# Norm factors from a table, and the one-hots of the edge sums on ScalarE

## The diff under test

The squares of keys and queries are now taken on ScalarE in the first projection, out of the tile that holds them; VectorE reduces them there and makes all factors at the end of that stage, in a table that the two passes of the mixing read. The temperature is loaded there too. In the key pass, the copy of the plain head into the features moves to ScalarE, and each tile's feature product comes right behind its values, the last one of a group included. In the edge sums the one-hots move from VectorE to ScalarE, as |lane - index| and then relu(1 - distance), with the function that the first attention used already.

```diff
+                def measure(n, u):
+                    dv.wait_ge(squared, n + 1)
+                    dv.tensor_reduce(norm2[:, bass.ds(n, 1), :, :], square[:, u:u + 1, :, :].rearrange("p o w (h d) -> p o w h d", h=H0),
+                                     AX, ALU.add).then_inc(norm2_ready, 1)
...
-                        after(dv, kept, n - BEHIND[j] + 1)
+                        after(dv, squared, n - BEHIND[j] + 1)
                         for c in range(CH):
                             dv.wait_ge(projected, CH * n + c + 1)
                             dv.tensor_tensor(outs[:, u, c * 512:(c + 1) * 512], pM[u][c][:, :],
                                              bias[:, c * 512:(c + 1) * 512], ALU.add).then_inc(outs_ready, 1)
+                        if real(n, 1):
+                            measure(n - 1, (j - 1) % GT % 2)
                         if j == 1 and not last:
                             norm(g + 1)
...
+                measure(NT - 1, (GT - 1) % 2)
+                dv.wait_ge(norm2_ready, NT)
+                dv.tensor_scalar(norm2[:, :, 0, :], norm2[:, :, 0, :], 1e-24, ROOT4 ** -2, ALU.max, ALU.mult)
+                dv.tensor_scalar(norm2[:, :, 1, :], norm2[:, :, 1, :], ROOT4 ** 2, 1e-24, ALU.mult, ALU.max).then_inc(clamped, 1)
+                dv.wait_ge(rooted, 1)
+                dv.reciprocal(k.factor[:, :, :, :], root[:, :, :, :]).then_inc(factored, 1)
+                dv.wait_ge(factored, 1)
+                dv.scalar_tensor_tensor(out=k.factor[:, :, 1, :], in0=k.factor[:, :, 1, :], scalar=ROOT4 ** 2,
+                                        in1=spread(temper[:, :], 1, NT), op0=ALU.mult, op1=ALU.mult)
...
                         ac.wait_ge(outs_ready, CH * n + 2)
-                        ac.copy(k.node[:, bass.ds(n, 1), :], outs[:, u:u + 1, 512:768]).then_inc(kept, 1)
+                        ac.copy(k.node[:, bass.ds(n, 1), :], outs[:, u:u + 1, 512:768])
+                        ac.wait_ge(outs_ready, CH * n + CH)
+                        after(ac, norm2_ready, n - BEHIND[j] + 1)
+                        ac.activation(square[:, u, :, :], outs[:, u, 768:W].rearrange("p (w c) -> p w c", w=3)[:, 0:3:2, :],
+                                      ACT.Square).then_inc(squared, 1)
                 loop(ac, NG, group)
+                ac.wait_ge(clamped, 1)
+                ac.activation(root[:, :, :, :], norm2[:, :, :, :], ACT.Sqrt).then_inc(rooted, 1)
...
+def edge_near(ac, b, u, k, t, s):
+
+
+    after(ac, s.hot_ready, b)
     for m in range(BATCH):
-        ins = dv.tensor_scalar(t.hot[:, u % DEEP, m, :], k.lane[:, :], k.rel[:, bass.ds(b * BATCH + m, 1)], None, ALU.is_equal)
-    ins.then_inc(s.hot_ready, 1)
+        ins = ac.activation(t.distance[:, m, :], k.lane[:, :], ACT.Abs, bias=k.rel[:, bass.ds(b * BATCH + m, 1)], scale=-1.0)
+    ins.then_inc(s.distance_ready, 1)
+    ac.wait_ge(s.distance_ready, b + 1)
+    after(ac, s.summed, b - DEEP + 1)
+    ac.activation(t.hot[:, u % DEEP, :, :], t.distance[:, :, :], ACT.Relu, bias=k.ones[:, 0:1], scale=-1.0).then_inc(s.hot_ready, 1)
...
-def feature_norms(dv, g, part, square, norm2, s):
-
-    dv.tensor_tensor(square[:, :, :], part, part, ALU.mult).then_inc(s.squared, 1)
-    dv.wait_ge(s.squared, g + 1)
-    dv.tensor_reduce(norm2[:, :, :], square[:, :, :].rearrange("p t (h d) -> p t h d", h=H0), AX, ALU.add).then_inc(s.norm2_ready, 1)
-    dv.wait_ge(s.norm2_ready, g + 1)
...
+            @block.scalar
+            def _(ac):
                 def group(g):
-                    pool.wait_ge(clamped, g + 1)
-                    pool.tensor_tensor(factor[:, :, :], norm2[:, :, :], k.power[:, 0:GT * H0].rearrange("p (t h) -> p t h", t=GT),
-                                       ALU.pow).then_inc(factor_ready, 1)
-                loop(pool, NG, group)
+                    for j in range(GT):
+                        n, u = g * GT + j, BUF3[j]
+                        ac.wait_ge(s.doubled, g + 1)
+                        after(ac, summed, n - BEHIND3[j] + 1)
+                        ac.copy(phi[:, u, :, SHIFTS * D0:FEAT - 1], double[:, j, :, 0:D0]).then_inc(line_ready, 1)
+                loop(ac, NG, group)
...
                     keys = kv[:, 0, :, :]
                     dv.wait_ge(kv_in, 32 * (g + 1))
-                    feature_norms(dv, g, keys, square, norm2, s)
-
-                    dv.tensor_scalar(norm2[:, :, :], norm2[:, :, :], 1e-24, ROOT4 ** -2, ALU.max, ALU.mult).then_inc(clamped, 1)
-                    if real(g, 1):
-                        feature(g * GT - 1, GT - 1)
-                    dv.wait_ge(factor_ready, g + 1)
 
                     after(dv, phi_ready, g * GT)
-                    feature_double(dv, g, keys, factor, double, s)
+                    after(dv, line_ready, g * GT)
+                    feature_double(dv, g, keys, k.factor[:, bass.ds(g * GT, GT), 0, :], double, s)
                     for j in range(GT):
                         n, u = g * GT + j, BUF3[j]
 
                         after(dv, summed, n - BEHIND3[j] + 1)
                         dv.tensor_scalar(vals[:, u, :, 0:1], spread(k.share[:, bass.ds(n, 1)], 1, H0), 1.0, None, ALU.mult)
                         dv.tensor_scalar(vals[:, u, :, 1:VW], kv[:, 1, j, :].rearrange("p (h d) -> p h d", h=H0),
-                                         k.share[:, bass.ds(n, 1)], None, ALU.mult)
-                        dv.tensor_copy(phi[:, u, :, SHIFTS * D0:FEAT - 1], double[:, j, :, 0:D0]).then_inc(vals_ready, 1)
-                        if j < GT - 1:
-                            feature(n, j)
+                                         k.share[:, bass.ds(n, 1)], None, ALU.mult).then_inc(vals_ready, 1)
+                        feature(n, j)
                 loop(dv, NG, group)
-                feature(NT - 1, GT - 1)
...
                     queries = q[:, 0, :, :]
                     dv.wait_ge(q_in, 16 * (g + 1))
-                    feature_norms(dv, g, queries, square, norm2, s)
-
-                    dv.tensor_scalar(norm2[:, :, :], norm2[:, :, :], ROOT4 ** 2, 1e-24, ALU.mult, ALU.max).then_inc(clamped, 1)
                     if real(g, 1):
                         divide(g * GT - 2, GT - 2)
-                    dv.wait_ge(factor_ready, g + 1)
-                    dv.scalar_tensor_tensor(out=scaled[:, :, :], in0=factor[:, :, :], scalar=ROOT4 ** 2, in1=spread(temper[:, :], 1, GT),
-                                            op0=ALU.mult, op1=ALU.mult).then_inc(tempered, 1)
-                    dv.wait_ge(tempered, g + 1)
                     after(dv, phi_ready, g * GT)
-                    feature_double(dv, g, queries, scaled, double, s)
+                    feature_double(dv, g, queries, k.factor[:, bass.ds(g * GT, GT), 1, :], double, s)
...
                 def slot(b, u, i, windows):
+                    pe.wait_ge(s.hot_ready, b + 1)
                     pe.wait_ge(s.weights_ready, b + 1)
                     edge_sum(pe, b, u, t, s, W)
...
             @block.scalar
             def _(ac):
+                edge_near(ac, 0, 0, k, t, s)
+
                 def slot(b, u, i, windows):
 
                     after(ac, s.summed, b - 1)
                     ac.copy(t.weighted[:, u % 2, :, C:W], k.odds[:, bass.ds(b * BATCH, BATCH), 0:H]).then_inc(s.weights_ready, 1)
+                    edge_near(ac, b + 1, u + 1, k, t, s)
                     mix.scalar(ac, i, u)
                 edge_loop(ac, slot, until=NT)
 
             @block.vector
             def _(dv):
                 mix.vector_start(dv)
-                edge_hot(dv, 0, 0, k, t, s, s.summed)
 
                 def slot(b, u, i, windows):
-                    edge_hot(dv, b + 1, u + 1, k, t, s, s.summed)
```

More of the change, by code:

```diff
@@ L356, in project_first @@
         outs = sb("outs", [P, 2, W])
+        square = sb("square", [P, 2, 2, C])
+        norm2 = sb("norm2", [P, NT, 2, H0])
+        root = sb("root", [P, NT, 2, H0])
+        temper = sb("temper", [P, H0])
         pT = [ps(f"pT{i}", [P, 512]) for i in range(2)]
         pM = [[ps(f"pM{i}{c}", [P, 512]) for c in range(CH)] for i in range(2)]
-        loaded, kept, xT_psum, xT_ready = sem("loaded"), sem("kept"), sem("xT_psum"), sem("xT_ready")
+        loaded, xT_psum, xT_ready = sem("loaded"), sem("xT_psum"), sem("xT_ready")
         projected, outs_ready, xn_kept = sem("projected"), sem("outs_ready"), sem("xn_kept")
+        squared, norm2_ready, clamped, rooted, factored = sem("squared"), sem("norm2_ready"), sem("clamped"), sem("rooted"), sem("factored")
         stored = [sem("stored0"), sem("stored1")]
@@ L369, in _ @@
                 sp.dma_start(bias[:, :], a["b_first"].partition_broadcast(P)).then_inc(loaded, 16)
+                sp.dma_start(temper[:, :], a["temperature"].partition_broadcast(P)).then_inc(loaded, 16)
                 def group(g):
@@ L387, in _ @@
             def _(dv):
-                dv.wait_ge(loaded, 48)
+                dv.wait_ge(loaded, 64)
+                def measure(n, u):
+                    dv.wait_ge(squared, n + 1)
```

(59 more changed lines are left out.)

## What the kernel has to compute

```python
xn = _layernorm(x, axis=-1)
x = x + _L0_gnn_ref(xn, src, dst, ...) + _L0_mix_ref(xn[None], ...)[0]
...
xn = _layernorm(x, axis=-1)
x = x + _L1_gnn_ref(xn, ..., src, dst) + _L1_mix_ref(xn[None], ...)[0]
...
def _L0_mix_ref(x, Wqkv, bqkv, Wproj, bproj, temperature):
    # 8 heads of D = 32
    def _normalize(t):
        n = jnp.linalg.norm(t, axis=-1, keepdims=True)
        return t / jnp.maximum(n, EPS)
    q = q * scale
    qn = _normalize(q) * (scale * temperature)
    kn = _normalize(k) * scale
    kv_mod = jnp.einsum('bhni,bhnj,bhne->bhije', kn, kn, vN)
    kv = jnp.einsum('bhnd,bhne->bhde', kn, vN)
    y = A * jnp.einsum('bhni,bhnj,bhije->bhne', qn, qn, kv_mod) + scale ** 2 * Bc * jnp.einsum('bhnd,bhde->bhne', qn, kv) + ...
...
def _L1_gnn_ref(h, W1, a1, W2, a2, src, dst):
    # twice: softmax of edge scores by destination, then
    m = jax.ops.segment_sum(alpha[:, :, None] * z[src], dst, num_segments=n)
```

## The kernel as it stood

| what | value |
|---|---|
| median of three executions | 4928.79 us |
| profiled execution, its span | 4916.86 us, 4915.2 us |
| busy share of PE, DVE, ACT, POOL | 70%, 52%, 23%, 34% |
| first projection, 50 to 200 us | PE busy 139.75 us, DVE 66.56, ACT 27.57, granted clock 0.98 |
| key pass, 840 to 1095 us | PE busy 134.36 us, DVE 166.97, ACT 0.00, POOL 52.40, granted clock 0.78 |
| query pass, 1095 to 1600 us | PE busy 441.43 us, DVE 203.44, ACT 174.43, POOL 43.68, granted clock 0.94 |
| first sums, 2822 to 3430 us | PE busy 361.88 us, DVE 401.68, ACT 54.22, POOL 415.77, granted clock 0.79 |
| second sums, 3790 to 4385 us | PE busy 368.13 us, DVE 309.17, ACT 28.25, POOL 441.11, granted clock 0.70 |
| one-hots of the sums on DVE (L482) | x904, 202.8 us busy, 281 ns median of one |
| one-hots of the first attention on ACT | distance 389 ns x456, one-hot 722 ns x114 (medians) |

### One profiled run, no edit

How to read it: one execution, slowest core, us unless ns; L and a number is a source line. 1 busy time by engine, 2 the same in 40 slices (tenths; PEclk the granted TensorE clock), 3 DMA queues, 4 the chain that set the end, 5 groups by cost and what they waited for, 6 DMA issues and landing times. The chain is left out here.

```text
span 4915.2 us, 64463 instructions
## 1 busy us (share of the span) xinstructions
PE 3440.9 (70%) x17517; PEld 2473.4 (50%) x17518; DVE 2552.5 (52%) x4954; ACT 1107.1 (23%) x2378; POOL 1694.3 (34%) x1615
## 2 busy tenths in 40 slices
PE   6877776559997888999957556655554666642793
PEld 2456665227775665777746534443443444432462
DVE  3578877664443211222249966666565555553233
ACT  1244443003333222222217500000100000001231
POOL 1377776120010100000000076666303777753003
PEclk9999999879998998999975578787755677665896
DMA  3466665100002000000014332222254333334113
GB/s 116 144 184 189 193 182 147 32 19 12 6 5 73 0 0 1 1 0 0 0 40 138 102 104 84 85 81 85 64 171 127 94 95 94 95 108 149 59 58 102
DMA packets 196344, 397.94 MB, mean 81 GB/s; under 512 B 35865, under 2 KB 96520, under 8 KB 196232
## 3 DMA queue, kind: packets, MB, share of 16 engines
q0 software_dynamic: 83840, 248.54, 17.8%
q1 hardware_dynamic: 112424, 148.40, 9.3%
HBM read 348.42 MB, written 48.79 MB: 81 GB/s over the span
## 5 line engine op out<-in xcount | busy, mean ns | idle before, releaser
L470 POOL DMA_INDIRECT sums_rows<-z_table,sums_index x896 | 927.6, 1035 | 344.1 <-issue 258.8
L526 PE MATMUL sums_p_sum<-sums_weighted,sums_hot 128*128 128x260 f32 (+1 forms) x1792 | 620.4, 507 | 514.3 <-DVE sums_weighted L2133 451.1
L526 PEld LDWEIGHTS sums_p_sum<-sums_weighted,sums_hot 128*128 128x128 f32 x1792 | 436.7, 253 | 685.6 <-issue 595.1
L470 POOL DMA_INDIRECT attend_first_rows<-kv_table,attend_first_index x448 | 461.4, 1030 | 153.7 <-issue 131.0
L2133 DVE TENSOR_TENSOR sums_weighted<-sums_rows,second_odds 128x1024 f32<-128x1024 f32 x224 | 272.9, 1218 | 135.3 <-DMA sums_rows<-z_table,sums_index 135.2
L515 PE MATMUL attend_first_p_look<-first_node,attend_first_hotT 128*128 x904 | 233.6, 403 | 141.5 <-DVE attend_first_product L635 141.0
L482 DVE TENSOR_SCALAR sums_hot<-kept_lane,edges_rel 128x128 f32<-128x128 f32 x904 | 202.8, 298 | 219.6 <-issue 213.9
L1336 DVE SCALAR_TENSOR_TENSOR experts_y<-experts_pS,experts_gate,experts_y 128x256 f32<-128x256 f32 x200 | 96.8, 484 | 346.9 <-PE experts_pS L1445 346.9
L2023 PE MATMUL odds_banks<-odds_es_parts,odds_hots 128*128 128x100 bf16 (+1 forms) x2688 | 187.5, 234 | 121.3 <-DVE odds_hots L1871 64.0
L515 PEld LDWEIGHTS attend_first_p_look<-first_node,attend_first_hotT 128*128 128x128 f32 x904 | 168.6, 196 | 205.3 <-issue 185.1
L538 DVE TENSOR_TENSOR edges_sums<-edges_sums,sums_p_sum 128x260 f32 (+1 forms) x448 | 188.8, 422 | 85.7 <-PE sums_p_sum L526 52.1
(11 more groups left out here) (412 smaller groups left out, 6201.0 us busy)
## 6 DMA issues: line engine op xcount, KB each, us to landing
odds_cast<-rows_dram SPq DMA_DIRECT2D x224, 256.0 KB, 3.5
sums_rows<-z_table,sums_index POOLq DMA_INDIRECT x896, 2.8
mix_qkv<-project_first_outs SPq DMA_DIRECT2D x25, 384.0 KB
slots<-route_zeros SPq DMA_DIRECT2D x60, 128.0 KB, 1.7
slot_experts_rows<-slots SPq DMA_DIRECT2D x60, 128.0 KB
results<-slot_experts_y SPq DMA_DIRECT2D x58, 128.0 KB
attend_first_rows<-kv_table,attend_first_index POOLq DMA_INDIRECT x448, 3.7
kv_table<-project_first_outs SPq DMA_DIRECT2D x25, 256.0 KB
```

The costliest lines, as they stand in the source:

```text
L470: pool.indirect_dma_start(t.rows[:, u, m, :], None, table, bass.IndirectOffsetOnAxis(ap=t.index[:, half, at:at + 1], axis=0)).then_inc(s.r ...
L526: ins = pe.matmul(t.p_sum[:, u % 2 * BP + m, 0:width], t.hot[:, u % DEEP, c, :], t.weighted[:, u % 2, c, 0:width], start=n == 0, stop=n == ...
```

## Measured

New time over old: 0.974, so faster.

The changed kernel takes 4802.79 us (median of four executions, 4787.84 to 4808.65) against 4927.0 us for the kernel before beside it: a ratio of 0.974, interval 0.9712 to 0.9768, or 124 us less. The profiled execution spans 4806.9 us against 4915.2, which is 108.3 us less: after, it was the slowest of the four (4808.65 us); before (4916.86 us), it was faster than all four beside the result.

What follows compares the result with a forecast made beforehand. VectorE was taken to pace the key pass, TensorE the query pass and GpSimd's gathers the sums. The terms gave 4928.8 - 70 - 18 - 35 + 8 = 4814 us; the prediction was 4812 us, 4765 to 4855.

Steps and rivals of the forecast that it cites:

- four stretches of the forecast: Whole kernel: key pass 70 us less, query pass 18 less, sums 35 less, first projection 8 more.
- The key pass: First mixing, paced by VectorE: 62 us over four boundaries and some 12 ahead of the first group, taken as 70 less.
- The order of the last feature product: Key pass, group boundaries: the product ahead of the wait for the next keys covers 4.7 of its 6.33 us.
- VectorE's wait for GpSimd's power of the norms: Key pass, group boundaries: the table removes this wait of 6.74 us, counted as 6.7 us a group.
- The query pass: Bound by TensorE, waiting 27.7 us for features; most starts with the norm factors, so 18 us less.
- The sums: Both edge sums, paced by GpSimd's gathers: one-hots off VectorE win mainly GpSimd's waits for weighted rows, 35 us less.
- The forecast's 62.9: Sums: GpSimd's waits for the weighted rows, 39.8 + 23.1 us, the main limit on the gain there.
- The danger, late one-hots on ScalarE: Sums: one-hots late behind second mixing's waits stretch 224 batches by 1 us, ending near 5070 us; slower given 0.03.
- the 5.3 of the forecast: Sums: length of a batch in us, against which ScalarE's one-hots cost 2.3 us.
- The first projection: Squares ahead of the next group's copies on ScalarE, about 1 us at four boundaries, plus a tail: 8 us more.
- The tail behind the last tile: First projection, at its end: the factor chain adds some 3 us.

## Afterwards

### Why the prediction was right, and where it was off

The forecast was 4812 us (4765 to 4855); 4802.79 us were measured, from 4927.0. All four stretches of the forecast moved the way it said. That the total came so near is in part luck: in the profiled executions the query pass gave 10.1 us more than forecast, and the first attention, unchanged code that the forecast did not count, took 13.2 us longer.

The largest cause is the key pass of the first mixing, 247.9 us before and 174.5 after: most of the time in which VectorE stood still at group boundaries is gone. Its waits for GpSimd's power (33.9 us) went, its waits for the next keys fell from 33.0 us to 15.2, and its own work on norms and line copies went. Two of these three parts were tried alone. Replacing only GpSimd's power by a square root on ScalarE and a reciprocal on VectorE took the pass to 212.5 us. Moving only the last feature product of a group ahead of the next keys took it to 230.9 us. The norms, 1.49 + 1.49 + 0.18 us in each of five groups, and the line copies that leave VectorE, 0.2 us in each of 25 tiles, come to about 20.8 us (5 x 3.16 + 25 x 0.2). This third part is counted from rows and has no run of its own; 21.0 us are left for it (73.4 - 35.4 - 17.0). The unchanged pass took 251.4 us in the kernel with the one-hots alone moved, so each of these differences carries some 3.5 us.

- **The key pass, forecast 70 us less, measured 73.4 less: the total right, one term too large.** The order of the last feature product, ahead of the wait for the next keys, was put at 4.7 us a boundary, 18.8 in all. Moved alone in the kernel before, it gave 17.0 us; undone in the changed kernel, it cost 12.8, 3.2 a boundary. There the waits for the next keys did grow by 18.1 us, but VectorE's waits for TensorE fell by 5.0 us. In the changed kernel it is the first tile of a group that TensorE runs slowly (its long products span 5.4 to 6.5 us there and 4.0 in the other tiles); with the product late, in the four groups with a next one it is the last tile (5.6 to 6.9 us).
- **VectorE's wait for GpSimd's power of the norms, put at 6.7 us a boundary: right in size, but for a reason that the forecast did not see.** In the kernel before, a feature product ran beside the power and seemed to hide part of it. It hid none of it: the power took 11.13 us beside the product and 6.75 us once the product was moved away, and VectorE's waits for it stayed at 34 to 35 us either way.
- **The query pass, forecast 18 us less, measured 28.1 less: the mechanism right, the size too small.** Of TensorE's 27.7 us of waits for features, 18 were forecast to go; 21.5 went, and a boundary cost more than its wait: the head products of neighbouring tiles lie 21.0 to 21.3 us apart there and about 16.8 elsewhere, for a wait of about 2.8 us. Behind such a wait the granted clock was 0.81 from 1200 to 1206 us, so TensorE ran partly at its lower level of 1.2 GHz; after the change it is 1.00 from 1057 to 1477 us, and every tile takes 16.8 us or less. The four boundaries give 17.6 us (4 x 4.4), and 10.0 us come from the start of the pass (from the last write of the key pass to the first head product 29.8 us before, 19.8 after), where norms and power no longer stand ahead of the first features. With the one-hots put back on VectorE, so that the table acts alone, the pass took 439.7 us; in the kernels without the table it took 467.2 to 468.2.
- **The sums, forecast 35 us less, measured 33.3 less: right in size, but not where and how it was thought.** The whole gain lies in the first sums, whose gathers go from 681.3 us to 648.0; the second sums stay at 621.4. With the one-hots moved alone, the kernel took 4897.13 us against 4928.67, and the two sums did the same; with the one-hots put back on VectorE in the changed kernel, the first sums took 678.7 us and the kernel 4839.7. GpSimd's gathers carry both passes. It waited for VectorE in the first alone, where the norms of the second mixing share VectorE's queue: 62.3 us, now 0.3. (The forecast's 62.9 held 0.6 us of waits for transfers.) Of that, 20.7 us went into longer gathers, 4.6 into longer index copies (6.2 to 10.8) and 3.1 into issue time (127.7 to 130.8): 62.0 - 28.4 = 33.6 us. The forecast's 35 us was a cut from 63 without that account, and it had the gathers beside VectorE become a little shorter, where they became longer. The cause is in the traces: 71 gathers of the first sums before and 101 after began inside VectorE's weighted product, and together they ran 32.7 and 55.1 us beyond their usual 0.946 us each.
- **The danger, late one-hots on ScalarE, did not come.** A batch costs four distances of 0.389 us and one step of 0.722 us on an engine that was nearly idle; a batch took 6.1 us in the first sums and 5.6 in the second before, not the 5.3 of the forecast. TensorE's weight loads waited for a one-hot 0.4 us in the first sums and 21.2 us in the second (6 times), where the gathers still took 621.4 us. The one table load of ScalarE in the first sums takes 1.28 us, although its square root is taken there 25 times between the absolute values and the one-hots. The Trainium skill, "ScalarE: Activation LUTs", section "Table sets: the hidden batching unit", says that cheap functions such as abs, relu and copy are in every set of tables; the single load agrees.
- **The first projection, forecast 8 us more, measured 10.8 more.** The tail behind the last tile grew by 2.6 us (from the last bias addition to the first gather 5.9 us before, 8.5 after), as thought. The forecast's terms, 4 us at boundaries and 3 for the tail, add up to 7 and not to its 8. The stretch ahead grew by 8.2 us rather than 4: TensorE waits 1.36 us instead of 0.41 for the first copies of a group, 3.8 us in all as thought, but it is also busy 4.1 us longer with the same products (139.4 to 143.5 us), at a granted clock of 0.96 in the stage instead of 0.99.
- **The first attention, not in the forecast, was 13.2 us longer in the profiled execution, and that cannot be put down to the change.** Its code is the same in every kernel. In the four kernels that have the projection of before it took 636.1, 641.1, 652.1 and 655.9 us; in the three with the table ahead of it 644.2, 649.4 and 654.3. What differs is the time of GpSimd's gathers and index copies: 475.4 us in the kernel before, 488.4 after, 13.0 of the 13.2 us. A small effect of the table stays possible below that spread.

### What to carry to other kernels

When an engine is meant to work in the shadow of another, look at the shadowed instruction's length with and without its neighbour: a power of 11.13 us that takes 6.75 alone was not hidden, only put off. Count at a boundary what TensorE loses in tile spacing, not only the wait itself. Moving work off an engine gains only in the stage where the pacing engine waits for it: here 0.9 us a batch came off VectorE in both passes of sums, and only the pass in which GpSimd waited for VectorE became shorter.

### What the runs showed of the hardware

In these kernels, VectorE's products with both inputs in SBUF stop GpSimd. In the first sums after the change, 126 of the 448 gathers began inside such a product: their median is 1.20 us, and the longest takes 2.00. Of the other 322, among them those that began inside a reduction or inside a product with an input in PSUM, the median is 0.946 us and none takes more than 1.04. This gather started 0.21 us into the weighted product; the timelines of GpSimd and of VectorE:

```profile
3054.64 0.95 POOL L498 DMA_INDIRECT sums_rows<-z_table,sums_index  x1 [0.30 <-issue]
3055.90 1.83 POOL L498 DMA_INDIRECT sums_rows<-z_table,sums_index  x1 [0.30 <-issue]
```

```profile
3055.69 1.22 DVE L2123 TENSOR_TENSOR sums_weighted<-sums_rows,second_odds 128x1024 f32<-128x1024 f32 x1
```

It took 1.83 us instead of 0.95 and ended 0.82 us after the product (3057.73 against 3056.91), nearly its whole length alone. Beside the feature product the power behaved alike: it began at 937.69 us, the product ended at 942.20, and the power ended at 948.82, 6.6 us later, which is nearly its whole length alone. The Trainium skill, "SBUF — State Buffer", section "Who interferes with whom", says that a VectorE instruction with two SBUF inputs contends with a GpSimd instruction that reads SBUF, and that the one that comes second is blocked until the first is done. Both stretches agree, with the power of 11.13 against 6.75 us.

The same explains why unchanged code varies. GpSimd copies 16 indices a partition 28 times in the first attention, and a copy takes 0.2 us or, in most other cases, about 1 us. The row of these copies in the kernel before (attention 641.1 us), with the sums alone changed (636.1) and with the order alone changed (655.9):

```profile
L465 POOL COPY attend_first_index<-edges_src x28: 196/212/1282, 196.8 to 804.2; 128x16 int32 x26, 128x16 int32<-128x16 int32 x2
```

```profile
L465 POOL COPY attend_first_index<-edges_src x28: 196/206/1231, 196.6 to 797.9; 128x16 int32 x26, 128x16 int32<-128x16 int32 x2
```

```profile
L465 POOL COPY attend_first_index<-edges_src x28: 197/1093/1264, 194.0 to 815.1; 128x16 int32 x26, 128x16 int32<-128x16 int32 x2
```

The median copy is 0.21 us in the two shorter ones and 1.09 in the longest. One long copy of the longest, and VectorE beside it:

```profile
281.87 1.19 POOL L465 COPY attend_first_index<-edges_src 128x16 int32 x1
```

```profile
281.79 1.22 DVE L628 TENSOR_TENSOR attend_first_weighted<-attend_first_rows,attend_first_weighted 128x1024 f32<-128x1024 f32 x1
```

It begins 0.08 us into a product with both inputs in SBUF and ends 0.05 us after it. In the seven kernels profiled, 94 of the 196 copies take 0.76 to 1.28 us; each of them begins inside this product or within 0.02 us of its start, and each ends 0.05 us after it. Of the other 102, 101 take 0.2 us, all of them begun outside the product. Copies and gathers together take 470.3 us of GpSimd in the shortest attention and 489.8 in the longest, which is 19.5 of the 19.8 us between them. Why an execution falls into one spacing of the two engines or the other stays open.
